# Attention and mixture of experts in one kernel: the low parts of expert 0's down weights are made two blocks later on VectorE

### What does this kernel compute?

```python
x = x + xattn(ctx_512, layernorm(x), Wq, Wk, gamma_raw)      # 4 x 256 x 256
xf = layernorm(x).reshape(-1, 256)
top_v, top_i = top_k(xf @ router_w.T, 2)
combine = sum(one_hot(top_i, 8) * softmax(top_v)[..., None], axis=1)
g = einsum('th,efh->etf', xf, gate_w)
u = einsum('th,efh->etf', xf, up_w)
y = einsum('etf,ehf->eth', silu(g) * u, down_w)
x = x + einsum('te,eth->th', combine, y)
```

### What was edited?

`w_low(0, 4)` and `w_low(0, 5)`, the down pieces of expert 0, leave the place ahead of `hidden(0, 0)`. The first is made behind `h_low(0, 0)`, where `w_low(1, 0)` was; the second behind `h_low(0, 1)`, with `w_low(1, 0)` after it. Nothing changes for the other experts. No work is added or dropped.

```diff
             x_lo(0)
-            for i in range(len(GU_PIECES), NP):
-                w_low(0, i)
             for e in range(E):
                 hidden(e, 0)
                 if e == E - 1:
                     weigh_transposed(e - 1)
                 hidden(e, 1)
                 h_low(e, 0)
-                w_low(e + 1, 0)
+                if e:
+                    w_low(e + 1, 0)
+                else:
+                    w_low(0, len(GU_PIECES))
                 hidden(e, 2)
                 h_low(e, 1)
-                if 0 < e < E - 1:
+                if e == 0:
+                    w_low(0, len(GU_PIECES) + 1)
+                    w_low(1, 0)
+                elif e < E - 1:
                     weigh_transposed(e - 1)
                 hidden(e, 3)
                 h_low(e, 2)
```

### Where does the old version spend its time?

One profiled execution on the slowest core, in us unless ns is written; L12 is line 12 of the kernel. 1 busy time (PEld: TensorE's weight loads), 2 busy tenths in 40 slices (PEclk: granted clock), 3 DMA queues, 4 the chain that ended last, 5 costly groups with the idle time before them and its releaser, 6 DMA issues.

```text
span 197.3 us, 3369 instructions
## 1 busy us (share of the span) xinstructions
PE 160.3 (81%) x1155; PEld 154.6 (78%) x1155; DVE 143.5 (73%) x392; ACT 106.7 (54%) x227; POOL 95.1 (48%) x136
## 2 busy tenths in 40 slices
PE   5940001999847999999999999999999999999930
PEld 5830001999837889999999999999999999999920
DVE  5557399988987498859859859849949949955410
ACT  2055898404550158487487487477477477544100
POOL 8278825005343770005835835835844844526260
PEclk9995555699965899999999999999999999999995
DMA  3899200003342249387388388379488321305040
GB/s 85 271 370 358 81 3 0 0 5 106 110 143 83 84 119 316 109 245 218 39 263 262 39 248 270 39 246 278 50 254 265 42 62 11 44 0 57 0 56 0
DMA packets 18499, 25.82 MB, mean 131 GB/s; under 512 B 6832, under 2 KB 12464, under 8 KB 18480
## 3 DMA queue, kind: packets, MB, share of 16 engines
q1 hardware_dynamic: 14464, 20.38, 30.4%
q0 software_dynamic: 3856, 5.06, 15.4%
q10 hardware_dynamic: 160, 0.15, 0.3%
HBM read 21.35 MB, written 4.49 MB: 131 GB/s over the span
## 4 chain that ended last, share of the span: by engine, by line
PE 68%; DVE 13%; POOL 7%; issue 5%; DMA 3%; ACT 1%; ACTq 0%; POOLq 0%; DVEq 0%
PE ps L550 17%; PE ps L509 12%; PE ps L515 12%; PE ps L510 11%; PE ps L376 4%; PE ps L499 3%; PE ps L560 2%; POOL out L1262 2%; DMA ctx_sb<-in_ctxT 1%; PE ps L380 1%; PE ps L421 1%; DVE stats L801 1%; DMA xg<-xn_rows,gather_ids 1%; PE ps L424 1%; POOL deviation L1189 1%
## 5 line engine op out<-in xcount | busy, mean ns | idle before, releaser
L1262 POOL DMA_INDIRECT out<-y,scatter_ids x24 | 39.5, 1645 | 55.2 <-DVE y L1062 50.1
L509 PE MATMUL ps<-xt_hi,w_hi 128*128 128x288 f32 (+1 forms) x176 | 50.3, 301 | 0.1
L510 PE MATMUL ps<-xt_hi,w_lo 128*128 128x288 f32 (+1 forms) x176 | 49.3, 295 | 0.0
L293 DVE TENSOR_TENSOR w_lo<-raw,w_hi 128x688 fp32r<-128x688 f32 (+2 forms) x48 | 39.9, 850 | 0.2
L515 PE MATMUL ps<-xt_lo,w_hi 128*128 128x288 f32 (+1 forms) x176 | 38.1, 298 | 0.0
L376 PE MATMUL ps<-ones_f 128*128 128x128 f32 x84 | 16.3, 368 | 22.8 <-DVEq L971 21.7
L1252 POOL DMA_INDIRECT xg<-xn_rows,gather_ids x24 | 27.7, 1156 | 12.8 <-issue 7.0
L509 PEld LDWEIGHTS ps<-xt_hi,w_hi 128*128 128x128 f32 (+1 forms) x176 | 32.6, 185 | 0.5 <-DVE att L1032 0.4
L376 PEld LDWEIGHTS ps<-ones_f 128*128 128x128 f32 x84 | 15.0, 274 | 22.9 <-DVEq L971 21.8
L510 PEld LDWEIGHTS ps<-xt_hi,w_lo 128*128 128x128 f32 (+1 forms) x176 | 32.8, 187 | 0.0
L716 ACT CAST w_hi<-raw 128x688 fp32r<-128x688 f32 (+1 forms) x42 | 32.5, 791 | 0.2
(11 more groups left out here) (158 smaller groups left out, 263.1 us busy)
## 6 DMA issues: line engine op xcount, KB each, us to landing
raw<-in_down SPq DMA_DIRECT2D x8, 640.0 KB
raw<-in_gate SPq DMA_DIRECT2D x8, 624.0 KB
raw<-in_up SPq DMA_DIRECT2D x8, 624.0 KB
xn_rows<-xn SPq DMA_DIRECT2D x2, 528.0 KB, 3.0
xs<-in_x SPq DMA_DIRECT2D x1, 1024.0 KB, 7.0
raw<-in_down_rest SPq DMA_DIRECT2D x16, 48.0 KB
raw<-in_gate SPq DMA_DIRECT2D x8, 64.0 KB
raw<-in_up SPq DMA_DIRECT2D x8, 64.0 KB
```

The lines of the kernel that those rows point to most:

```text
L293: return ns.tensor_tensor(w_lo[slot][:, c0:c1], raw[slot][:, c0:c1], w_hi[slot][:, c0:c1].bitcast(F32), ALU.subtract)
L509: nc.tensor.matmul(out, w_hi[s][:, c:c + width], xt_hi[:, k, :], start=(k == 0), stop=False)
L510: nc.tensor.matmul(out, w_lo[s][:, c:c + width], xt_hi[:, k, :], start=False, stop=False)
L1262: pool.indirect_dma_start(out=out_rows, in_=y[e % 2][t][:], in_offset=None, out_offset=bass.IndirectOffsetOnAxis(ap=scatter_ids[0:rows, c: ...
```

### How long did it take before?

| What | Value |
|---|---|
| Median of 3 runs (lowest, highest) | 199.7 us (199.6, 199.94) |
| The profiled execution: its time, its span | 199.0 us, 197.3 us |
| Busy over the span: TensorE, VectorE, ScalarE | 81%, 73%, 54% |
| Share of the chain that ended last: TensorE, VectorE | 68%, 13% |
| TensorE busy, 83.70 to 98.60 us (about one expert) | 14.90 of 14.90 us |
| TensorE busy, 66.00 to 71.40 us | 5.09 of 5.40 us |
| Load of expert 2's weights: first issue | 71.36 us |
| First cast of expert 2's weights on ScalarE | 85.16 us |

### What was expected?

TensorE, busy almost without a gap in the experts' stage, was taken to set the end. A gain of at most 0.40 us is used up, leaving 0.4 to 0.5 us of loss: 200.1 us, range 199.5 to 200.6.

### Did it help?

Run time stayed within half a per cent, up by 0.41%.

The changed kernel took 200.67 us (median of 11 runs) against 199.92 us for the kernel before (11 runs): ratio 1.0041, 95% interval 1.0027 to 1.0055, so 0.5 to 1.1 us slower. The profiled executions took 200.41 us (span 198.7) and 199.0 us (span 197.3).

A forecast was written before the change was run, and what follows sets the result against it.

The forecast's parts named there:

- The stall before block 2: TensorE, expert 0: block 2 waits for the first hidden value; removing 0.30 us plus 0.10 us restart gains 0.40 us at most.
- 0.10 us of restart: TensorE: the first matmul after a stall is longer by 0.10 us; saved at block 2, paid again at block 5.
- The new stall before block 5: Expert 0: hidden value 3 starts 1.18 us later on VectorE, at 76.62, so TensorE's block 5 starts 0.38 us late, near 77.13.
- the whole 0.40 us: TensorE before block 2 of expert 0: most the change could gain, 0.30 us of stall plus 0.10 us of restart.
- The load: Expert 2's weights: issued near 75.8 instead of 71.3, up to 9.7 us long, landing about 85.5 at worst; first cast near 85.6.
- a miss would add some tenths: Expert 2's load: should just fit before its first cast; if it did not, some tenths of a us more.

### Why was the prediction right in its direction and wrong in its size?

**Main cause.** The change made the kernel slower mostly because the load of expert 2's weights waits for the last low piece of expert 0. The piece was made later, so the load was issued 4.3 us later (75.69 us instead of 71.36), and ScalarE's first cast of these weights then waited 1.72 us for it. The silu behind the cast, the hidden value and TensorE's blocks 3 to 5 of expert 1 followed. With the load alone issued late (4.7 us later than before), and the order on VectorE as it was, the kernel lost 1.0 to 1.7 us (ratio 1.0068, interval 1.0048 to 1.0087), 0.96 us of it seen within the experts' stage. With the changed order and the load issued early, the wait was gone and the stage ran 1.02 us shorter than in the changed kernel. The clearest timed pair has no stall before block 5 in either kernel and differs only in the issue of the load: 1.0065 times the time of before (1.0043 to 1.0087) with the late load, 0.9990 (0.9974 to 1.0007) with the early one.

**The stall before block 2: right.** The forecast was that 0.30 us of waiting and 0.10 us of restart go away. Block 2 started at 71.43 instead of 71.83 us, in an execution whose stage began 0.10 us earlier; its first matmul took 0.30 us instead of 0.40.

**The new stall before block 5: right in kind, too large in size.** The forecast moved the whole 1.91 us of the two down pieces and their rest in front of hidden value 3, took off 0.73 us of idle time, and came to a loss of 0.4 to 0.5 us. In their new place the three took 0.88 + 0.60 + 0.34 = 1.82 us from start to start, and the idle time was worth 0.81 us, because in back-to-back work an instruction starts 0.37 us after one that is busy for 0.45. Measured from the beginning of the stage, value 3 started 0.99 us later than before (76.33 - 68.64 against 75.44 - 68.74), not 1.18, and block 5 was 0.17 us later, not 0.38; the 0.10 us of a restart came as forecast. With the changed order and the load issued early, the stage was 0.22 us over that of the kernel before (timed ratio 1.0024, interval 1.0006 to 1.0041). With expert 1's first piece moved one place further as well, block 5 had no stall and the stage was 0.39 us shorter than before the change, close to the whole 0.40 us; the timed interval, 0.9974 to 1.0007, allows that but doesn't show it.

**The load: the step that failed.** The prediction saw that the load moves, and judged that it "should just fit": up to 9.7 us long, landing near 85.5 us, with the cast at 85.6. The cast that waited for it went on at 87.02. From its first issue (75.69 us) the load took 11.33 us and not 9.7, 1.6 us more, and the cast was wanted 0.3 us earlier, at 85.30, as TensorE lost less than forecast; with 0.1 us of forecast slack and 0.1 us of earlier issue taken off, these make the wait of 1.72 us.

The 9.7 us had been read from the end of the traffic in the kernel before, where nothing waited for the load (the last two columns are the busy share of the DMA engines and GB/s):

```profile
81.00:81.25 0.25, 0.25 (x4) 0.25 (x3) 0.25 (x2) 0.25 (x1) 0.00 (x0) 1.00 0.09 25
81.25:81.50 0.25, 0.25 (x4) 0.25 (x4) 0.25 (x2) 0.25 (x1) 0.00 (x0) 1.00 0.00 0
```

As a length of the traffic that was nearly right. In slices of a tenth of a microsecond the last packet ended 9.8 us after the first issue there (by 81.2 us), 9.8 us with the load issued half as late (by 83.9), and 9.9 to 10.0 us with the load late and the next one held back (between 86.2 and 86.3). What was left out is the time from the last packet to the release of whoever waits: in the last of these kernels the waiting engines went on at 87.02 and 87.06, 0.7 to 0.8 us after it. The Trainium skill, "DMA: Bandwidth & Descriptors", section on the anatomy of one DMA, says of transfers issued by GpSimd that the semaphore fires only after the last byte is confirmed in the target memory, and that this makes up most of a fixed cost of about 2.0 us. These loads are issued by SyncE; the gap in this trace agrees in kind.

So 1.0 us of the 1.6 us is explained: 0.2 to 0.3 us of traffic and 0.7 to 0.8 us behind the last packet. The remaining 0.6 us is the difference between the changed kernel (11.33 us from issue to release) and the one with the next load held back (10.71 us). Up to 9.1 us after the issue the two loads ran alike, with 1409 and 1410 of 1424 packets done; in the changed kernel the last ones then fell together with the next load's packets, which start at 85.1 us. Whether those delayed them stays open, since there is one trace of each.

**The sum.** Forecast were 0.4 to 0.5 us of loss, all on VectorE and TensorE. Found were about 0.2 us there and about 1.0 us from the load in the traces, while the timed ratio gives 0.5 to 1.1 us for the two together. The load was the largest term and stood in the sum with nothing, beside the remark that "a miss would add some tenths". Here the late load didn't stay off the path, because its first reader stands in program order ahead of work that TensorE needs. So the forecast of slower came out mostly for a reason that it had judged not to matter; the part that it did count was half as large as forecast. Of the distance from the predicted 200.1 us to the 200.67 us measured, 0.2 us is the kernel before, which took 199.92 us beside the changed kernel and 199.7 us when the forecast was made.

**A rival that fell.** That the stall before block 5 carries the loss: with that stall removed and the load left late, block 3 of expert 1 waited 1.01 us for its hidden value, and the kernel took 1.0065 times the time of before (interval 1.0043 to 1.0087), no less than the changed kernel (1.0041, interval 1.0027 to 1.0055).

### What carries over to other kernels?

When a piece of work is moved in program order, list every semaphore that it raises and who waits on it, the loading queue above all: here a reordering on VectorE was paid for by a DMA. Take the length of a load from its first issue to the release of something that truly waited for it; the end of its traffic in a run where it had slack is only a lower bound. If a load's parts overwrite buffers that become free at different times, each part can wait for its own: issuing gate and up at the first hidden value, when the buffers that they overwrite were free, took the 1.7 us wait away.

### What had not been expected of the hardware

The same load (2.2 MB in nine transfers, 1424 packets) took 11.33, 10.86, 10.71 and 11.65 us from first issue to release in four kernels. Its packets alone took 9.8 to 10.0 us from the first issue in the three kernels that issue it in one go and where their end can be seen, whether the load was issued at 71.36, 74.07 or 76.31 us. In the two later ones they end in a trickle of about 2 us at 3 to 22% of the DMA engines' time; in the kernel before the share falls from 0.43 to nothing within a microsecond (80.25 to 81.25). What makes the trickle isn't known; the next load doesn't, since the trickle is also there with that load held back. How much of the spread between 10.7 and 11.7 us comes from the next load, and how much varies from run to run, is open as well, since a trace shows one execution of each kernel.
